# Second layer of a two-layer convolution kernel: inverse transform earlier in a PE step, output projection in six parts, VectorE's filter products amid its taps

## What was changed

TensorE does the transform back ahead of the forward transform in a step. The output projection goes by output tile m (three of them): the product of the first 128 channels for both halves of the pixels is one part, and that of the last 64 channels another, one step later; there the second half of the pixels takes its data and its weights from partitions 64 to 127, and the contraction is over 64 rows instead of 128 with zeros. So the weight rows are loaded twice, where a memset cleared them. The GELU of the 64 channels writes to partitions 64 to 127 (it was followed by a copy to the side), and the gate of these channels is in two halves of the pixels, each on its own partitions. VectorE adds the residual of both halves of m in one step, and a step's taps are split into those before the filter product and those after it; the second chain of taps ends a step earlier. ScalarE writes the window before the centre product of the pooled tile in step 4.

```diff
...
-                         (wo[:, 0, :], wout[0:P]), (wo[0:REST, 1, :], wout[P:H2]),
+                         (wo[:, 0, :], wout[0:P]), (wo[0:REST, 1, :], wout[P:H2]), (wo[REST:, 1, :], wout[P:H2]),
...
-                nc.gpsimd.memset(wo[REST:, 1, :], 0.0).then_inc(t_zeroed, 1)
-                pool.wait_ge(t_zeroed, 2)
+                pool.wait_ge(t_zeroed, 1)
...
-            GELU_REST_AT, ASIDE_AT, GELU_AT, GATE_AT = 0, 1, 3, 4
-            TAPS_AT = {5: (0, 0, 3, 1), 6: (0, 3, 6, 1), 7: (0, 6, 8, 1), 0: (1, 0, 2, 2), 1: (1, 2, 4, 2), 2: (1, 4, 6, 2),
-                       3: (1, 6, 8, 2)}
-            OUT_AT = {5: (0, 2), 6: (1, 2), 7: (2, 2), 0: (3, 3), 1: (4, 3), 2: (5, 3)}
-            SUM_AT = {6: (0, 2), 7: (1, 2), 0: (2, 3), 1: (3, 3), 2: (4, 3), 3: (5, 3)}
+            GELU_REST_AT, GELU_AT, GATE_AT = 0, 3, 4
+            TAPS_AT = {4: (0, 0, 0, 1, 1), 5: (0, 1, 3, 4, 1), 6: (0, 4, 6, 7, 1), 7: (0, 7, 8, 8, 1),
+                       0: (1, 0, 2, 3, 2), 1: (1, 3, 4, 5, 2), 2: (1, 5, 7, 8, 2)}
+            OUT_AT, OUT_REST_AT = {5: (0, 2), 7: (1, 2), 1: (2, 3)}, {6: (0, 2), 0: (1, 3), 2: (2, 3)}
+            SUM_AT = {7: (0, 2), 1: (1, 3), 3: (2, 3)}
...
-            aside = xs[0:REST, 2, 2, :]
+            aside = xs[REST:2 * REST, 2, 2, :]
...
-                def project_out(b, c, s, w):
+                def project_out(b, c, s, m):
                     g = b * NC + c
-                    m, h = w // 2, w % 2
                     n = W if tail(c) else HALF
-                    from_ = 0 if tail(c) else h * HALF
-                    if w == 0:
-                        pe.wait_ge(gated, g + 1)
-                    after(pe, summed, g * OUTS + w - 1)
-                    to = out_ps[w % 2][:, 0:n]
-                    nc.tensor.matmul(to, wo[:, 0, m * P:(m + 1) * P], y[:, s, 0, from_:from_ + n], start=True, stop=False)
-                    nc.tensor.matmul(to, wo[:, 1, m * P:(m + 1) * P], y[:, s, 1, from_:from_ + n],
-                                     start=False, stop=True).then_inc(out_ready, 1)
+                    if m == 0:
+                        pe.wait_ge(freed, g + 1)
+                    after(pe, summed, g * OUTS + 2 * m)
+                    for h in range(1 if tail(c) else 2):
+                        nc.tensor.matmul(out_ps[h][:, 0:n], wo[:, 0, m * P:(m + 1) * P], y[:, s, 0, h * HALF:h * HALF + n],
+                                         start=True, stop=False)
+                def project_out_rest(b, c, s, m):
+                    n = W if tail(c) else HALF
+                    if m == 0:
+                        pe.wait_ge(gated, b * NC + c + 1)
+                    for h in range(1 if tail(c) else 2):
+                        own = slice(h * REST, (h + 1) * REST)
+                        last = nc.tensor.matmul(out_ps[h][:, 0:n], wo[own, 1, m * P:(m + 1) * P], y[own, s, 1, h * HALF:h * HALF + n],
+                                                start=False, stop=True)
+                    last.then_inc(out_ready, 1)
                 def slot(b, k, odd):
                     for j in range(NBLK):
@@ -1565,14 +1573,18 @@
                             project(b, k, odd, j)
                         if opening(b, k) and j in (1, 3):
                             tensor[j // 2](pe)
+                        if transformed(b, k, j - INV_LAG):
+                            transform_back(b, k, j - INV_LAG)
                         if transformed(b, k, j - COEF_LAG):
                             transform(b, k, j - COEF_LAG)
-                        if transformed(b, k, j - INV_LAG):
-                            transform_back(b, k, j - INV_LAG)
                         if j in OUT_AT:
-                            w, back = OUT_AT[j]
+                            m, back = OUT_AT[j]
                             if chunk_at(b, k, back):
-                                project_out(*chunk_at(b, k, back), place(b, odd, back), w)
+                                project_out(*chunk_at(b, k, back), place(b, odd, back), m)
+                        if j in OUT_REST_AT:
+                            m, back = OUT_REST_AT[j]
+                            if chunk_at(b, k, back):
+                                project_out_rest(*chunk_at(b, k, back), place(b, odd, back), m)
...
-                        after(act, out_ready, (g - 1) * OUTS)
+                        after(act, out_ready, (g - 1) * T)
...
+                            write_window(b, k, place(b, odd, 0 if j >= INV_LAG else 1), j - INV_LAG)
...
-                                nc.scalar.activation(y[0:REST, s, 1, 0:n], y[0:REST, s, 1, 0:n], ACT.Gelu
-                                                     ).then_inc(rest_done, 1)
-                            if j == ASIDE_AT:
                                 after(act, gated, g)
-                                nc.scalar.copy(aside[:, 0:n], y[REST:2 * REST, s, 1, 0:n]).then_inc(rest_done, 1)
+                                nc.scalar.activation(aside[:, 0:n], y[0:REST, s, 1, 0:n], ACT.Gelu).then_inc(rest_done, 1)
...
-                    dve.wait_ge(rest_done, 2 * g + 2)
+                    dve.wait_ge(rest_done, g + 1)
                     dve.wait_ge(freed, g + 1)
-                    nc.vector.tensor_tensor(y[0:REST, s, 1, 0:n], y[0:REST, s, 1, 0:n], aside[:, 0:n],
-                                            ALU.mult).then_inc(gated, 1)
+                    m = n if tail(c) else HALF
+                    last = nc.vector.tensor_tensor(y[0:REST, s, 1, 0:m], y[REST:2 * REST, s, 1, 0:m], aside[:, 0:m], ALU.mult)
+                    if not tail(c):
+                        last.then_inc(first_rest, 1)
+                        dve.wait_ge(first_rest, b * C + c + 1)
+                        last = nc.vector.tensor_tensor(y[REST:2 * REST, s, 1, m:n], y[REST:2 * REST, s, 1, m:n], aside[:, m:n],
+                                                       ALU.mult)
+                    last.then_inc(gated, 1)
                 def add_residual(b, c, s, w):
                     g = b * NC + c
                     if w == 0:
                         dve.wait_ge(r_loaded[s], (g - s) * 8 + 16)
-                    dve.wait_ge(out_ready, g * OUTS + w + 1)
+                    dve.wait_ge(out_ready, g * T + w // 2 + 1)
                     if tail(c) and w % 2:
                         dve.wait_ge(summed, g * OUTS + w)
@@ -1794,21 +1811,21 @@
                             vector[j // 2](dve)
                             if j == 6:
                                 dve.sem_inc(coefs_ready, 1)
-                        i, n0, n1, back = TAPS_AT.get(j, (0, 0, 0, 0))
-                        conv = chunk_at(b, k, back) if n1 else None
-                        if conv and n0:
-                            add_tap(*conv, place(b, odd, back), i, n0)
-                        if j in SUM_AT:
-                            w, past = SUM_AT[j]
-                            if chunk_at(b, k, past):
-                                add_residual(*chunk_at(b, k, past), place(b, odd, past), w)
+                        i, n0, n1, n2, back = TAPS_AT.get(j, (0, 0, 0, 0, 0))
+                        conv = chunk_at(b, k, back) if n2 else None
                         if j == GATE_AT and chunk_at(b, k, 2):
                             gate(*chunk_at(b, k, 2), place(b, odd, 2))
-                        if conv and n0 and n0 + 1 < n1:
-                            add_tap(*conv, place(b, odd, back), i, n0 + 1)
+                        for n in range(n0, n1):
+                            if conv:
+                                add_tap(*conv, place(b, odd, back), i, n)
+                        if j in SUM_AT:
+                            m, past = SUM_AT[j]
+                            for w in (2 * m, 2 * m + 1):
+                                if chunk_at(b, k, past):
+                                    add_residual(*chunk_at(b, k, past), place(b, odd, past), w)
                         if transformed(b, k, j - COEF_LAG):
                             filter_block(b, k, j - COEF_LAG)
-                        for n in range(n0 + 2 if n0 else n0, n1):
+                        for n in range(n1, n2):
                             if conv:
                                 add_tap(*conv, place(b, odd, back), i, n)
                 over_slots(dve, slot)
```

More of the change, by code:

```diff
@@ L1121, in _ @@
                     last.then_inc(t_scales, 1)
-                pe.wait_ge(f_weights, 16 * 8)
+                pe.wait_ge(f_weights, 16 * 9)
                 nc.tensor.matmul(filter_ps, spread, half_filter, start=True, stop=True).then_inc(filter_ready, 1)
@@ L1165, in _ @@
                                        gram_ps[b][own].rearrange("p (r s j) -> p s r j", s=2, j=HC)[:, s]).then_inc(t_qk, 1)
-                act.wait_ge(f_weights, 16 * 8)
+                act.wait_ge(f_weights, 16 * 9)
                 nc.scalar.copy(wi_high[:], wi_raw).then_inc(wi_split, 1)
@@ L1411, in two_layers @@
             freed = sem("f_freed")
-            gated = sem("f_gated")
```

(5 more changed lines are left out.)

## What the kernel has to compute

```
t  = einsum('bchw,oc->bohw', x, w_in)                 # 384 -> 384
tp = t.reshape(b, hid, hb, 8, wb, 8)
tf = rfft2(tp, axes=(3, 5)) * fft_filter              # per channel, 8x8 blocks
t  = irfft2(tf, s=(8, 8), axes=(3, 5)).reshape(b, hid, h, w)
t  = depthwise_conv3x3(t, w_dw)
x1, x2 = t[:, :192], t[:, 192:]
x  = x + einsum('bchw,oc->bohw', gelu(x1) * x2, w_out) # 192 -> 384
```

## The kernel as it stood

| | |
|---|---|
| time, median of 3 runs | 3875.86 us (3865.54 to 3876.83) |
| profiled execution, its own time | 3866.32 us |
| its span in the profile | 3864.4 us |
| second layer, roughly | from 2600 us to the end |
| busy in 3000 to 3400 us, PE | 366.81 us of 400 |
| VectorE | 316.71 us |
| ScalarE | 292.27 us |
| GpSimd | 290.09 us |
| granted TensorE clock there | 0.98 |

### Its profile

One profiled execution on the slowest core, in us unless ns is written; L12 is line 12 of the kernel. 1 busy time (PEld: TensorE's weight loads), 2 busy tenths in 40 slices (PEclk: granted clock), 3 DMA queues, 4 the chain that ended last, 5 costly groups with the idle time before them and its releaser, 6 DMA issues. The chain is left out here.

```text
span 3864.4 us, 57623 instructions
## 1 busy us (share of the span) xinstructions
PE 3481.3 (90%) x18564; PEld 2794.5 (72%) x18564; DVE 3294.4 (85%) x3353; ACT 2853.1 (74%) x3967; POOL 2901.3 (75%) x1289
## 2 busy tenths in 40 slices
PE   0599999999999999999999599998999998999997
PEld 0587878878787878878787478887676675766764
DVE  7689999999999999999999856665788887888888
ACT  0289999999998999999999522225777776777774
POOL 1179898888999898898988655555777776777775
PEclk9999999999999999999999699999999999999998
DMA  9611222222123222212121379994232333233232
GB/s 369 258 65 63 73 70 73 71 72 74 61 85 88 74 70 72 79 64 74 63 71 55 132 277 383 379 383 158 97 138 107 146 138 115 98 140 146 106 123 102
DMA packets 207644, 503.66 MB, mean 130 GB/s; under 512 B 13396, under 2 KB 96356, under 8 KB 207076
## 3 DMA queue, kind: packets, MB, share of 16 engines
q1 hardware_dynamic: 183492, 439.13, 31.1%
q10 hardware_dynamic: 16768, 58.83, 3.8%
q0 software_dynamic: 7200, 3.54, 0.5%
HBM read 310.36 MB, written 155.71 MB: 121 GB/s over the span
## 5 line engine op out<-in xcount | busy, mean ns | idle before, releaser
L898 DVE SCALAR_TENSOR_TENSOR banks<-u,taps,banks 128x1024 f32<-128x1024 f32 x1344 | 1681.9, 1286 | 95.1 <-ACT banks L725 75.7
L849 POOL TENSOR_TENSOR pool_y<-pool_y,product 128x1024 f32<-128x1024 f32 x512 | 1224.4, 2391 | 191.8 <-ACT product L725 128.7
L1709 POOL TENSOR_TENSOR p_x<-p_x,f_product 128x1024 f32<-128x1024 f32 (+1 forms) x272 | 616.5, 2266 | 188.1 <-ACT f_product L1621 161.7
L725 ACT ACTIVATE product<-u,taps 128x1024 f32<-128x1024 f32 x640 | 731.2, 1168 | 5.7 <-POOL pool_y L849 5.7
L610 PE MATMUL banks<-x_high,wq_high 128*128 128x512 f32 x1728 | 725.1, 420 | 0.0
L610 PE MATMUL banks<-x_high,wq_low 128*128 128x512 f32 x1728 | 683.6, 396 | 0.0
L610 PE MATMUL banks<-x_low,wq_high 128*128 128x512 f32 x1728 | 682.9, 395 | 0.0
L1762 DVE SCALAR_TENSOR_TENSOR banks<-f_u,taps,banks 128x1024 f32<-128x1024 f32 (+1 forms) x510 | 626.7, 1229 | 8.9 <-ACT banks L1621 1.2
L714 ACT ACTIVATE u<-banks,bias 128x512 f32<-128x512 f32 x576 | 405.3, 704 | 147.9 <-PE banks L610 147.9
L610 PEld LDWEIGHTS banks<-x_low,wq_high 128*128 128x128 f32 x1728 | 325.3, 188 | 79.5
L1241 POOL TENSOR_TENSOR low<-loaded,high 128x1024 fp32r<-128x1024 f32 x96 | 228.8, 2411 | 191.8 <-ACT high L1180 191.8
(11 more groups left out here) (212 smaller groups left out, 6910.7 us busy)
## 6 DMA issues: line engine op xcount, KB each, us to landing
st_x<-in_x SPq DMA_DIRECT2D x32, 1536.0 KB, 11.4
loaded<-v_scratch SPq DMA_DIRECT2D x32, 1536.0 KB, 14.1
p_x<-in_x SPq DMA_DIRECT2D x32, 1536.0 KB, 15.9
x_scratch<-p_x ACTq DMA_DIRECT2D x32, 1536.0 KB, 13.1
loaded<-x_scratch SPq DMA_DIRECT2D x32, 1536.0 KB, 9.6
p_x<-x_scratch SPq DMA_DIRECT2D x30, 1536.0 KB, 6.7
out<-p_x SPq DMA_DIRECT2D x30, 1536.0 KB, 5.6
a_x<-in_x SPq DMA_DIRECT2D x29, 1536.0 KB, 7.0
```

What stands on the lines that cost most here:

```text
L725: return nc.scalar.activation(image(to), shifted(t, tap), ACT.Copy, scale=taps[:, t, tap:tap + 1])
L849: nc.gpsimd.tensor_tensor(to, to, product[:, ADDED.index((e, i)) % PRODUCTS], ALU.add).then_inc(pooled, 1)
L898: nc.vector.scalar_tensor_tensor(image(to), shifted(t, tap), taps[:, t, tap:tap + 1], image(acc[d % 2]), ALU.mult, ALU.add).then_inc(done, 1)
L1709: nc.gpsimd.tensor_tensor(to, to, product[:, i % PRODUCTS, 0:height(c) * W], ALU.add).then_inc(pooled, 1)
```

## Measured

Slower: a run takes 1.6% more time than it did.

The changed kernel takes 3931.36 us (median; 3928.49 to 3935.46) against 3871.46 us for the kernel before (now the median of four runs), a ratio of 1.0158 with a 95% interval of 1.0141 to 1.0175. It lies in the second layer: from that layer's first projection to the end of the trace the kernel before needs 1230.3 us (2634.1 to 3864.4), the changed kernel 1289.8 us (2643.9 to 3933.7).

What follows compares the result with a forecast made beforehand. Most of a 36.24 us slot was taken as TensorE-bound, with VectorE next. Of 2.6 + 2.9 - 1.2 us about half, 2.2 us a slot, was counted: 34 x 2.2 = 75 us, to 3800 us, between 3762 and 3848.

Steps and rivals of the forecast that it cites:

- the paired sums: Second layer's output projection: each part needs two sums of 0.68 us before starting, estimated at 0.6 us waiting in two parts.
- VectorE stays at some 30 us of work a slot: Second layer: VectorE, at some 30 us of work a slot, becomes the next limit after TensorE.
- The two half-row products of a pair overlap, 2.6 us a slot: TensorE's 64-channel output products: pairs overlap, three of six 0.86 us go, and PE's floor falls to 30.9 us.
- Taps ahead of the filter product fill 2.9 us of idle time: VectorE, each second-layer slot: ready taps fill about 2.9 us idled before a filter product, waiting for a transform back.
- The count of 34 full slots: Second layer: about 34 full slots of 36.24 us, by which the 2.2 us gain a slot was multiplied.
- The slower ending that was named: Output projection: half-row products run serially and three parts wait for paired sums, 1.2 us a slot, 3915 us; slower 0.06.

Runs made afterwards that it cites:

- The orders alone: Kernel before with only the change's table and split of taps, VectorE's order in a step, and TensorE's and ScalarE's order: 3837.94 us, ratio 0.9915.

## Review

### Why the prediction was wrong

The forecast was 3800 us, 75 us faster; the kernel came out 60 us slower. The main cause is a collision for which the prediction's sum has no term. The change cuts VectorE's gate of the 64 channels, one multiplication of two SBUF tiles (1.22 us), into two halves of 0.69 us. GpSimd's subtraction, which also reads SBUF, becomes ready at that moment, and in 23 slots of the trace it starts before the second half does. VectorE's second half then stands still until GpSimd's operation, 2.36 us in most of them, is over, and takes 2.74 to 2.90 us. That delays all of VectorE's work behind it by 2 us. In six of these slots the granted clock also falls behind TensorE's wait for VectorE's sums (2.56 us in one, where the next products took 3.68 us for 1.98). With this subtraction alone made to wait for the gate, the same kernel takes 3871.16 us against 3868.72 for the kernel before, a ratio of 1.0003: the whole loss is gone. Where the gate was made one operation again, together with full-row products, the kernel took 3883.71 us, so by a second edit that leaves no cut most of the loss goes too. The sizes fit: 23 x 2.0 us and 6 x 1.65 us for the slots with the lower clock behind that wait are 56 of 60 us. In the kernel before, the gate was one operation and had already started when the subtraction came; it was GpSimd that lost 0.3 to 0.7 us, and that cost nothing that the runs show.

The collision explains the loss and not the whole miss. Without it the kernel stands at 3871.16 us, where it was, and still 71 us above the forecast; the waits for the paired sums, below, held most of that.

The Trainium skill has this rule (SBUF — State Buffer, Who interferes with whom): a VectorE instruction with two SBUF inputs and a GpSimd instruction that reads SBUF exclude each other, and issue order decides which blocks. The trace agrees, both ways round: 2.89 us for 0.69 on VectorE where GpSimd was 0.01 us ahead, 2.86 us for 2.36 on GpSimd where VectorE was 0.06 us ahead.

Point by point:

- VectorE stays at some 30 us of work a slot: this is the step that failed. It held only where the halves were not separated (VectorE is busy 30.3 us from 3019.18 to 3055.61 us); where they were it was 32.3 to 32.5 us. The cut gate was counted at its old price, by its elements, and nothing was put down for what may come between its halves, though the timeline of GpSimd before shows a subtraction that starts during the gate in 28 of 34 slots.
- The two half-row products of a pair overlap, 2.6 us a slot: they do overlap, but a pair of half-row products costs 1.27 us between full-row products, for 1.70, and not 0.86. So 1.3 us a slot, half of the forecast. The Trainium skill says (TensorEngine Tiling (Array Packing), Key Properties) that a change of tiling mode drains the engine; the 0.4 us above a single product's 0.86 agree with such a price, but no run separates it.
- Of these 1.3 us little came through. With the collision away, going back to full rows cost 12.5 us, 0.47 us a slot.
- The paired sums, counted at 0.6 us of waiting in two parts, 1.2 us a slot: this term was too small as well, and it hides the gains. TensorE waits 12.3 us for sums in 220 us of the second image, about 2.2 us a slot, where before it waited for none. A part now fills both output banks, so the next cannot start until both sums are done, where before it used one bank while VectorE emptied the other. The transform of the next step stands behind the part on TensorE, and VectorE's next filter product behind the transform, so that each engine's wait becomes the other's. With the collision away, moving the two sums ahead of the step's taps gave 51 us (3871.16 to 3820.53), and TensorE's wait for the sums went from 13.0 to 1.9 us in 220.
- Taps ahead of the filter product fill 2.9 us of idle time, counted at about half: right in kind. The orders alone, on the kernel before, gave 31 us, 3837.94, or 1.05 us a slot (36.25 to 35.20). The 2.9 us are one wait of several: in front of all filter products VectorE idled 31.9 us in 220 before, 5.3 us a slot, and 16.7 us with the orders alone.
- The count of 34 full slots is too high: a gain of 1.86 us a slot (36.24 to 34.38) came to 51 us, which is 27 slots.
- The slower ending that was named, products that do not overlap and waits for sums, was half right: the waits came, the overlap came too, and without the collision the two left the kernel at 3871.16 us and not at the 3915 named.

Against the kernel before at 3868.72 us, the 63 us are, by differences of the runs, the orders at -31, the output projection in pairs with half rows at +33 (3871.16 less 3837.94), and the collision at +60. The second of these is a difference between two kernels that also differ in GpSimd's added wait, whose own price was not tried, and in the GELU without its copy and the gate in halves. It is for the greater part a matter of where the sums stand: with the subtraction held back and the sums first, the same pairs end at 3820.53 us, 17 us below the orders alone. What the half rows are worth with the sums first was not tried.

### What to carry to other kernels

Before one VectorE operation on two SBUF tiles is cut in two, look at what GpSimd has ready in that moment: the cut is a door, and who comes through it may hold the rest for its own length; a wait on the engine that is off the path closes the door. When a pair of banks is filled as one part, place the operations that empty it first in the step, or the two engines take turns. A floor that falls on the busiest engine is worth only what the waits between the engines let through: here 0.47 of 1.3 us.

### What the runs showed of the hardware

It was not expected that a start 0.01 us earlier decides which engine stands still: slots of one kernel, with the same instructions, fell into two kinds 2 us apart, and in the first image they partly alternated. A granted clock of 0.67 over 5.18 us followed TensorE's 2.56 us of idle time, and it was back at 1.00 in the next 5.62 us; after 1.07 us of idle time in another slot it stayed at 1.00. But after 2.57 us, at 2921.45 us of the same execution, it stayed at 1.00 as well: the idle time just before did not decide alone.
